# Cross attention and a gated feed-forward layer: the first batch's preparation in another order, three low halves of z on GpSimd, and the last output tile in two halves

## The chip, the cores and the metric

The kernel runs on one core of a Trainium2 chip. The metric is the device time of one execution in microseconds (us); lower is better. Five engines work side by side, each through its own list of instructions in the order written: TensorE (PE; its weight loads are listed as PEld), VectorE (DVE), ScalarE (ACT), GpSimd (POOL) and SyncE (SP), whose list here holds nearly all DMA issues. They wait for each other only through semaphores.

## The reference

```python
def xattn(x, weight):                       # x: 4 x 512 x 512, weight = ctx: 4 x 512 x 512
    xq = quant_dequant_act_1x128(x)         # per row and 128 columns: amax, scale to 448, round to fp8, back
    wq = quant_dequant_weight_128x128(weight)
    return jnp.einsum('emk,enk->emn', xq, wq)
def ffn(x, W1, W2, W3):                     # W1, W3: 2048 x 512, W2: 512 x 2048
    hidden = jax.nn.silu(x @ W1.T) * (x @ W3.T)
    return fwht(hidden) @ W2.T              # fwht: Walsh-Hadamard transform over 2048
x = x + xattn(layernorm(x), ctx)            # layernorm without gain or bias
x = x + ffn(layernorm(x), W1, W2, W3)       # the output
```

## The kernel before

There are four batches (NB) of 512 rows, each four row tiles (TI) of 128; D = 512 is four chunks (KC), H = 2048 sixteen (HC). Values that need more than fp16 are held as a high and a low half, and a product of two such pairs is three matmuls. Each batch has a gate phase (`gate_phase`, 32 groups of 12 matmuls, W1 into `ps_g` and W3 into `ps_u`; z, the second normalised x, is the moving operand in `zt`), while ScalarE applies silu and VectorE multiplies and splits the result into `h_hi` and `h_lo`, and a down phase (`down_phase`, four tiles of 48 matmuls into `ps_d`), after which VectorE adds the result to x (`store`) and SP writes it out. The products of the attention of the next batch (`product`, `side_product`) are slipped between the matmuls of these phases.

Ahead of the first gate phase stands the preparation, which has nothing to hide behind. It consists of these strands:

- *W2*: sixteen tiles are loaded (`load_w2`), turned (`turn_w2`), multiplied by a 128-wide Hadamard matrix (`mix_w2`), with ScalarE copying between (`stage_w2`, `store_w2`); three of four column blocks go through DRAM and back (`write_mixed`, `read_mixed`), one is turned again (`turn_again`, `stage_again`). Sixteen folds (`fold_w2`) finish it; their results are placed by ScalarE (`place_w2`, folds 0 to 11) and VectorE (`place_late`, 12 to 15). Fold f waits for the placing of fold f - 2.
- *x and ctx*: `context_unit` and `x_unit` on VectorE scale the tiles, `round_tile` on GpSimd rounds them, `turn_q` on SP transposes them by DMA.
- *Attention*: main tiles 0, 1 and 3 have twelve products (numbers 0 to 11) through two banks of `ps_x`; VectorE adds each to x (`add_product`). Product n waits for addition n - 2. Tile 2 (SIDE) goes over `ps_g`: `side_product`, `scale_side` on ScalarE, `add_side` on GpSimd.
- *z*: per tile statistics (`y_stats`, VectorE), a root (`root_z`, GpSimd), an offset (`z_offset`, VectorE), the high half (`high_first_z`, ScalarE), z itself in fp32 and then the low half. For tiles 0 and 1 GpSimd makes z and low half (`first_z`), for tiles 2 and 3 VectorE (`last_first_z`, `low_z`). `turn_first_z(i)` on TensorE transposes the high half (s = 0) and the low half (s = 1); `store_first_z` and `store_low_z` copy them into `zt`.
- *W1, W3*: row blocks j are loaded into a ring of four slots, squared for their norm (`norm_w13`, ScalarE), scaled (`scales_w13`), split (`high_w13`, `low_w13`) and transposed by DMA (`turn_w13`); blocks 0 to 2 are done ahead of the gate phase, block j + 3 during its step j.

The first gate phase waits for all of z in `zt`, all folds placed and all additions. The waits of the low halves that the change and the prediction speak of:

```python
def turn_first_z(i):                                    # TensorE, s = 1
    pe.wait_ge(*((first_zlo, i + 1) if i < 2 else (last_zlo, i - 1)))
    if i: pe.wait_ge(zlo_stored, i)
def fold_w2(f):
    if f >= 2: pe.wait_ge(*((w2_placed, f - 1) if f < LATE + 2 else (late_placed, f - LATE - 1)))
def high_first_z(i):                                    # ScalarE
    act.wait_ge(nmz_done, i + 1)
    if i >= 2: act.wait_ge(zlo_turned, i - 1)
```

Of the kernel before, what the change touches and what calls it, by code (L numbers as in the profile page):

```python
# [13 lines left out]
P = 128  # L14
# [30 lines left out]
def xattn_ffn(nc, x, ctx_w, w1, w2, w3, eye32_in, eye16_in, had_in, out):  # L45
# [12 lines left out]
    FIRST_DOWN_MAIN = ((), (1, 3, 5, 7, 9, 11, 13, 15), (1, 3, 5, 7), ())  # L58
# [17 lines left out]
    with ExitStack() as stack:  # L76
# [118 lines left out]
        out_ready = sem("out_ready")  # L195
        sc13_done = sem("sc13_done")
# [32 lines left out]
        down_ready = sem("down_ready")  # L229

# [39 lines left out]
        def _(sp):  # L270
# [69 lines left out]
            for t in range(10):  # L340
# [38 lines left out]
            for b in range(1, NB):  # L379
# [8 lines left out]
                for i in range(TI):  # L388
                    store(b, i)
            for i in range(TI):  # L390
                sp.wait_ge(y_out[i], 16 * NB)

        @block.tensor
        def _(pe):
# [47 lines left out]
            def turn_first_z(i):  # L442
                for s in range(2):
# [5 lines left out]
                    else:  # L449
                        pe.wait_ge(*((first_zlo, i + 1) if i < 2 else (last_zlo, i - 1)))  # L450
# [107 lines left out]

            pe.wait_ge(const_in, 32)
# [4 lines left out]
            for t in range(HC):  # L564
                turn_w2(t)
                if t:
                    mix_w2(t - 1)
            mix_w2(HC - 1)
            product(0, 0)
            turn_again(0)  # L570
            product(0, 1)
            turn_again(1)
            product(0, 2)
            fold_w2(0)
            turn_again(2)
            product(0, 3)
            fold_w2(1)
            side_product(0, 0)
            turn_again(3)
            product(0, 4)  # L580
            fold_w2(2)
            turn_again(4)
            side_product(0, 1)
            product(0, 5)
            fold_w2(3)
            turn_again(5)
            side_product(0, 2)
            product(0, 6)
            side_product(0, 3)
            product(0, 7)  # L590
            fold_w2(4)
            turn_again(6)
            product(0, 8)
            fold_w2(5)
            turn_again(7)
            product(0, 9)
            turn_first_z(0)
            fold_w2(6)
            product(0, 10)
            fold_w2(7)  # L600
            product(0, 11)
            fold_w2(8)
            fold_w2(9)
            fold_w2(10)
            turn_first_z(1)
            fold_w2(11)
            fold_w2(12)
            fold_w2(13)
            turn_first_z(2)
            fold_w2(14)  # L610
            fold_w2(15)
            turn_first_z(3)
            for b in range(NB):
                gate_phase(b)
                down_phase(b)

        @block.scalar
        def _(act):
# [138 lines left out]
            stage_again(1)  # L757
            high_w13(0)
            place_w2(0)
            stage_again(2)  # L760
            place_w2(1)
            scale_side(0, 0)
            stage_again(3)
            place_w2(2)
            stage_again(4)
            scale_side(0, 1)
            place_w2(3)
            stage_again(5)
            high_first_z(0)
            norm_w13(1, junk_first)  # L770
            scale_side(0, 2)
            scale_side(0, 3)
            place_w2(4)
            stage_again(6)
            place_w2(5)
            stage_again(7)
            store_first_z(0)
            place_w2(6)
            place_w2(7)
            high_w13(1)  # L780
            place_w2(8)
            high_first_z(1)
            place_w2(9)
            place_w2(10)
            store_first_z(1)
            place_w2(11)
            high_first_z(2)
            high_first_z(3)
            norm_w13(2, junk_first)
            store_first_z(2)  # L790
# [37 lines left out]
        def _(pool):  # L828
# [24 lines left out]
            def first_z(i, low):  # L853
                k = i % 2
                pool.wait_ge(rootz_done, i + 1)
                nc.gpsimd.tensor_scalar(zb[:, k, :], x_tile(0, i), mv2[:, i, 0:1], rs2[:, i:i + 1], ALU.subtract,
                                        ALU.mult).then_inc(first_zs, 1)
                if low:
                    pool.wait_ge(first_zs, i + 1)
                    pool.wait_ge(zhi_done, i + 1)  # L860
# [490 lines left out]
```

## Time and profile before

| what | us |
|---|---|
| median of three runs | 594.35 (593.23 to 594.72) |
| the profiled execution | 592.47 |
| its span, first to last instruction | 590.7 |
| start of the first gate phase | 71.92 |
| busy time of TensorE, VectorE, ScalarE, GpSimd | 560.6, 353.1, 208.8, 116.0 |

The profile is one execution. A row of the timeline gives the start and the length in us, the engine, the line of the kernel, the operation, output <- input with shapes, and the number of instructions merged in it; in brackets stands how long the engine had idled and what ended that. In a table by stage (windows) each engine has its busy time and its instruction count, PEclk is the clock that TensorE was granted as a share of full speed, and the last two columns are the DMA engines' busy share and rate.

### The profile page before, as it was taken

To read this page: it belongs to the slowest core of one execution; us is meant where nothing else is said; L and a number is where in the kernel's file an instruction comes from. 1 tells how busy PE (TensorE), PEld (TensorE's weight loads), DVE (VectorE), ACT (ScalarE), POOL (GpSimd) and SP (SyncE) were. 2 spreads that over 40 slices of the span, in tenths; PEclk is the share of its full clock that TensorE was granted. 3 is DMA by queue.
4 is the path that set the end of the run, shared out by engine and by line. 5 is a ranking of instruction groups with operands and counts; after the bars stand their busy time and mean duration, and the time that the engine had idled before them with its cause. 6 is when DMAs were issued, how large, how long until landed. Compare 5 with 4: busy or idle time off the path is not lost.

```text
span 590.7 us, 7209 instructions
## 1 busy us (share of the span) xinstructions
PE 560.6 (95%) x2570; PEld 256.3 (43%) x2570; DVE 353.1 (60%) x822; ACT 208.8 (35%) x386; POOL 116.0 (20%) x105
## 2 busy tenths in 40 slices
PE   2886899999999999999999999999999999999997
PEld 1462344443333444444444444444444444444443
DVE  6888889889898467876752187867740122222101
ACT  1786777987645122332230012332130122222000
POOL 1666323213014034420000053410000000000000
PEclk9999999999999999999999999999999999999999
DMA  8899589998401331310012210100031000000000
GB/s 284 217 321 327 105 197 196 210 203 179 115 13 33 90 98 28 89 20 0 1 36 72 76 49 18 28 10 1 1 72 53 18 1 1 1 1 1 19 18 36
DMA packets 85171, 47.82 MB, mean 81 GB/s; under 512 B 65680, under 2 KB 72080, under 8 KB 84880
## 3 DMA queue, kind: packets, MB, share of 16 engines
q1 hardware_dynamic: 78944, 44.22, 29.8%
q10 hardware_dynamic: 6192, 3.15, 1.9%
q8 instruction: 20, 0.33, 0.2%
q14 instruction: 15, 0.12, 0.1%
HBM read 24.28 MB, written 7.34 MB: 54 GB/s over the span
## 4 chain that ended last, share of the span: by engine, by line
PE 72%; DVE 11%; DMA 5%; ACT 4%; issue 3%; SPq 2%; POOL 2%; ACTq 0%; POOLq 0%; DVEq 0%
PE ps_d L546 24%; PE ps_g L494 22%; PE ps_u L494 21%; DVE wn L1073 3%; DMA ring<-in_L_ffn_W_dram 2%; PE ps_x L474 2%; DVE x_sb L1007 1%; DMA qt_x<-qb 1%; DMA w<-in_L_ffn_W_dram 1%; SPq L301 1%; DVE h_lo L1093 1%; PE ps_g L409 1%; DVE ps_d L1086 1%; PE ps_u L439 1%; PE ps_d L400 1%
## 5 line engine op out<-in xcount | busy, mean ns | idle before, releaser
L494 PE MATMUL ps_g<-zt,w 128*128 128x512 f16 x768 | 176.2, 379 | 2.0 <-DMA w<-wn 1.0
L494 PE MATMUL ps_u<-zt,w 128*128 128x512 f16 x768 | 176.2, 379 | 0.8 <-DMA w<-wn 0.7
L546 PE MATMUL ps_d<-w2s,h_hi 128*128 128x512 f16 x512 | 152.3, 379 | 2.1 <-DVE x_sb L1133 1.3
L494 PEld LDWEIGHTS ps_g<-zt,w 128*128 128x128 f16 x768 | 74.8, 98 | 93.2 <-DMA w<-wn 2.6
L494 PEld LDWEIGHTS ps_u<-zt,w 128*128 128x128 f16 x768 | 74.8, 98 | 92.3 <-DMA w<-wn 2.3
L546 PE MATMUL ps_d<-w2s,h_lo 128*128 128x512 f16 x256 | 97.0, 379 | 0.0
L736 ACT CAST h_hi<-ps_d 128x512 f16<-128x512 f32 x64 | 37.3, 583 | 153.7 <-DVE ps_d L1086 153.6
L1086 DVE SCALAR_TENSOR_TENSOR ps_d<-hid,hid_sc,ps_u 128x512 f32<-128x512 f32 x64 | 48.1, 752 | 72.0 <-PE ps_u L494 59.4
L729 ACT ACTIVATE hid<-ps_g,silu_sc 128x512 f32<-128x512 f32 x64 | 43.7, 683 | 97.0 <-PE ps_g L494 97.0
L546 PEld LDWEIGHTS ps_d<-w2s,h_hi 128*128 128x128 f16 x512 | 49.3, 98 | 64.3 <-issue 5.2
L839 POOL TENSOR_TENSOR zb<-zb,mb 128x512 f32<-128x512 f32 x28 | 37.0, 1321 | 148.3 <-DVE mb L951 141.1
L1093 DVE TENSOR_TENSOR h_lo<-ps_d,h_hi 128x512 f16<-128x512 f32 x64 | 44.2, 691 | 35.8 <-ACT h_hi L736 35.7
L1007 DVE SCALAR_TENSOR_TENSOR x_sb<-ps_x,coef,x_sb 128x128 f32<-128x128 f32 x224 | 61.3, 343 | 4.0 <-PE ps_x L474 3.7
L1133 DVE SCALAR_TENSOR_TENSOR x_sb<-ps_d,outmul,x_sb 128x512 f32<-128x512 f32 x16 | 11.9, 748 | 81.0 <-PE ps_d L546 81.0
L546 PEld LDWEIGHTS ps_d<-w2s,h_lo 128*128 128x128 f16 x256 | 25.0, 98 | 30.2
L843 POOL TENSOR_TENSOR qb<-zb,mb 128x512 f16<-128x512 f32 x28 | 35.8, 1278 | 3.8
L870 POOL TENSOR_TENSOR rs<-ve,half 128x1 f32<-128x1 f32 x16 | 9.8, 616 | 100.9 <-DVE ve L1021 100.9
L1073 DVE SCALAR_TENSOR_TENSOR wn<-ring,sc,wn 128x512 f16<-128x512 f32 x32 | 25.7, 843 | 0.9 <-ACT wn L671 0.7
L474 PE MATMUL ps_x<-qt_ctx,qt_x 128*128 128x512 f16 x56 | 21.7, 388 | 3.1 <-DVE x_sb L1007 3.1
L671 ACT ACTIVATE wn<-ring,sc 128x512 f16<-128x512 f32 x32 | 21.3, 716 | 2.0 <-DVE sc L1054 2.0
L692 ACT ACTIVATE zb<-x_sb,nm,rs 128x512 f32<-128x512 f32 x12 | 9.7, 808 | 33.2 <-DVE nm L1026 23.5
L1034 DVE TENSOR_TENSOR hid<-zb,hid 128x512 f16<-128x512 f32 x14 | 9.7, 689 | 16.2 <-ACT hid L694 15.2
(114 smaller groups left out, 409.0 us busy)
## 6 DMA issues: line engine op xcount, KB each, us to landing
ring<-in_L_ffn_W_dram SPq DMA_DIRECT2D x32, 256.0 KB, 3.2
ctx_sb<-in_ctx_dram SPq DMA_DIRECT2D x16, 256.0 KB, 4.0
x_sb<-in_x_dram SPq DMA_DIRECT2D x16, 256.0 KB, 3.9
w<-in_L_ffn_W_dram SPq DMA_DIRECT2D x16, 256.0 KB, 6.6
out_dram<-x_sb SPq DMA_DIRECT2D x16, 256.0 KB, 2.0
w_mixed_dram<-w2s ACTq DMA_DIRECT2D x2, 1024.0 KB, 7.4
w_mixed_dram<-h_hi ACTq DMA_DIRECT2D x1, 1024.0 KB, 8.2
h_lo<-w_mixed_dram SPq DMA_DIRECT2D x1, 1024.0 KB, 7.6
```

Of the source, the lines that this page charges most:

```text
L474: nc.tensor.matmul(ps_x[:, n % 2, :], qt_x[:, kb, i * P:(i + 1) * P], qt_ctx[:, kb, :], start=True, stop=True).then_inc(g_ready, 1)
L494: last = nc.tensor.matmul(bank, w13[:, w, wt, j * P:(j + 1) * P], zt[:, z, :], start=n == 0, stop=n == 3 * KC - 1)
L546: last = nc.tensor.matmul(ps_d[:, i % 2, :], ht[:, at:at + P], cols(w2s_f16, (2 * c + s) * D, D), start=n == 0, stop=n == 3 * HC - 1)
L671: nc.scalar.mul(wn[:, slot(j, w), 0:D], ring[:, slot(j, w), :], cols(sc13, j * 2 + w, 1)).then_inc(w13_hi_done, 1)
L729: nc.scalar.activation(hid[:, j % 2, :], ps_g[:, j % 2, :], ACT.Silu, scale=cols(silu_sc, j, 1)).then_inc(silu_done, 1)
L736: nc.scalar.copy(cols(h_hi, j * S, S), ps_d[:, j % 2, :]).then_inc(hhi_done, 1)
L839: nc.gpsimd.tensor_tensor(v, v, mb[:, k, :], ALU.add).then_inc(pool_step, 1)
L843: nc.gpsimd.tensor_tensor(qb[:, u % 4, :], v, mb[:, k, :], ALU.subtract).then_inc(q_done, 1)
L1007: last = nc.vector.scalar_tensor_tensor(out=y, in0=ps_x[:, n % 2, nb * P:(nb + 1) * P], scalar=cols(coef, (i * KC + kb) * TI + nb, 1), in1 ...
L1073: nc.vector.scalar_tensor_tensor(out=wn[:, s, D:2 * D], in0=ring[:, s, :], scalar=cols(sc13, j * 2 + w, 1), in1=wn[:, s, 0:D], op0=ALU.mul ...
L1086: nc.vector.scalar_tensor_tensor(out=ps_d[:, k, :], in0=hid[:, k, :], scalar=cols(hid_sc, j, 1), in1=ps_u[:, k, :], op0=ALU.mult, op1=ALU. ...
L1093: nc.vector.tensor_tensor(cols(h_lo, j * S, S), ps_d[:, j % 2, :], cols(h_hi, j * S, S), ALU.subtract).then_inc(hlo_done, 1)
```

## The change

On GpSimd `first_z` now makes z and low half for tiles 0, 1 and 2 and comes behind all side additions; VectorE does tile 3 alone, with z in `mb` instead of `zb`. On TensorE products 0 and 1 move in among the W2 steps, the side products and `turn_first_z(0)` move ahead, and more folds stand behind the turns of z. ScalarE and VectorE follow: all twelve additions now come ahead of `low_w13(0)`. On SP two W2 loads go ahead of x tiles 2 and 3; the maxima of x are taken two tiles at a time. In the down phases one product, one statistic and two stores change places. The last tile's 48 matmuls become 96 of half width, into two banks, with two stores and two transfers.

```diff
-    FIRST_DOWN_MAIN = ((), (1, 3, 5, 7, 9, 11, 13, 15), (1, 3, 5, 7), ())
+    FIRST_DOWN_MAIN = ((), (1, 3, 5, 7, 9, 11, 13, 15), (1, 3, 7, 9), ())
 # SP
             def load_x(b):
+                    if b == 0 and i == 2:
+                        load_w2(0)
+                        load_w2(1)
...
+            for s in range(2):
+                sp.wait_ge(*((out_ready, NB * TI) if s else (half_out, 1)))
+                half = slice(s * (D // 2), (s + 1) * (D // 2))
+                sp.dma_start(out_rows[NB * S - P:NB * S, half], x_tile(NB - 1, TI - 1)[:, half]).then_inc(y_out[TI - 1], 16)
 # TensorE
-                        pe.wait_ge(*((first_zlo, i + 1) if i < 2 else (last_zlo, i - 1)))
+                        pe.wait_ge(*((first_zlo, i + 1) if i < TI - 1 else (last_zlo, 1)))
...
+            def last_tile():
+                pe.wait_ge(out_ready, NB * TI - 2)
+                for s, done in ((0, half_ready), (1, down_ready)):
+                    n = 0
+                    for c in range(HC):
+                        at = c * S + (TI - 1) * P
+                        for ht, k in ((h_hi, 0), (h_hi, 1), (h_lo, 0)):
+                            last = nc.tensor.matmul((ps_d[:, 1, 0:D // 2], ps_g[:, 0, 0:D // 2])[s], ht[:, at:at + P],
+                                                    cols(w2s_f16, (2 * c + k) * D + s * (D // 2), D // 2),
+                                                    start=n == 0, stop=n == 3 * HC - 1)
+                            n += 1
+                    last.then_inc(done, 1)
```

The new order of TensorE after the W2 steps (products 0 and 1 stand behind `mix_w2(13)` and `mix_w2(14)`), of ScalarE from `place_w2(0)` and of GpSimd from `root_z(0, 0)`:

```python
# TensorE
mix_w2(15); product 2; turn_again(0); product 3; turn_again(1); product 4; fold 0; turn_again(2)
product 5; side 0; fold 1; product 6; turn_again(3); side 1; product 7; fold 2; product 8; side 2
fold 3; product 9; side 3; fold 4; turn_first_z(0); product 10; fold 5; product 11; folds 6 to 8
turn_first_z(1); folds 9 to 11; turn_first_z(2); folds 12 to 15; turn_first_z(3)
# ScalarE
place 0; high_w13(0); stage_again(2); scale_side 0; place 1; stage_again(3); scale_side 1; place 2
high_first_z(0); scale_side 2; place 3; scale_side 3; place 4; store_first_z(0); norm_w13(1)
place 5 to 7; high_first_z(1); high_w13(1); place 8; store_first_z(1); place 9; high_first_z(2)
place 10, 11; high_first_z(3); store_first_z(2); norm_w13(2); store_first_z(3); high_w13(2)
# GpSimd
root_z 0; add_side 0, 1, 2; root_z 1; add_side 3; first_z(0); root_z 2; first_z(1); root_z 3; first_z(2)
```

```diff
 # VectorE, first batch
-            for i in range(TI):
-                x_max(0, i)
-            x_scales(0, 0, TI)
 # (now x_max 0, 1 and x_scales ahead of context_unit(0, 3); x_max 2, 3 and x_scales behind x_unit(0, 1))
-            for g in range(4):
+            for g in range(12):
                 add_product(0, g)
+                if g == 0:
+                    scales_w13(0)
+                if g in (3, 7):
+                    y_stats(0, g // 4)
                 if g == 5:
                     z_offset(0, 0)
+            z_offset(0, 1)
+            y_stats(0, 2)
+            y_stats(0, 3)
             low_w13(0)
             scales_w13(1)
+            z_offset(0, 2)
+            z_offset(0, 3)
+            last_first_z()
             store_low_z(0)
             low_w13(1)
             store_low_z(1)
+            last_low_z()
             place_late(LATE)
+            store_low_z(2)
             place_late(LATE + 1)
+            scales_w13(2)
             place_late(LATE + 2)
             place_late(LATE + 3)
             store_low_z(3)
 # VectorE, first down phase
-            y_stats(1, 2)
-            store(0, 1)
             for g in range(8, 12):
                 add_product(1, g)
+                if g == 8:
+                    y_stats(1, 2)
                 if g == 9:
                     z_offset(1, 1)
+                    store(0, 1)
 # VectorE, later down phases
+                store(b, 0)
                     if b + 2 < NB:
                         for i in range(TI):
                             context_max(b + 2, i)
-                for i in range(TI):
+                for i in range(1, TI if after else TI - 1):
                     store(b, i)
+            store_last()
...
+            def store_last():
+                for s, bank, ready, done in ((0, ps_d[:, 1, :], half_ready, half_out), (1, ps_g[:, 0, :], down_ready, out_ready)):
+                    dve.wait_ge(ready, 1 if s == 0 else NB * TI)
+                    y = x_tile(NB - 1, TI - 1)[:, s * (D // 2):(s + 1) * (D // 2)]
+                    nc.vector.scalar_tensor_tensor(out=y, in0=bank[:, 0:D // 2], scalar=outmul[:, 0:1], in1=y,
+                                                   op0=ALU.mult, op1=ALU.add).then_inc(done, 1)
```

## Rows read from the trace of the kernel before

**Rows 1.** The page's chain of waits, share of the span by engine.

```profile
PE 72%; DVE 11%; DMA 5%; ACT 4%; issue 3%; SPq 2%; POOL 2%; ACTq 0%; POOLq 0%; DVEq 0%
```

**Rows 2.** Busy time by stage: preparation, down phases of batches 1 and 2.

```profile
0.00:71.92 71.92, 50.51 (x218) 27.91 (x219) 59.33 (x144) 44.93 (x93) 36.24 (x34) 0.98 0.89 255
...
291.45:335.25 43.80, 42.48 (x197) 19.10 (x196) 16.45 (x43) 6.44 (x9) 1.49 (x3) 1.00 0.18 42
...
420.72:463.02 42.30, 42.30 (x197) 19.18 (x196) 14.18 (x39) 6.44 (x9) 1.10 (x2) 1.00 0.18 44
```

**Rows 3.** Timeline of TensorE at the end of the preparation.

```profile
41.10 1.08 PE L439 MATMUL ps_u<-h_lo,had 128*128 128x512 f32 x2
...
54.23 0.40 PE L454 MATMUL ps_d<-eye,hid 128*128 128x128 f16 x4 [2.07 <-POOL hid L861]
...
57.29 0.61 PE L474 MATMUL ps_x<-qt_ctx,qt_x 128*128 128x512 f16 x1 [1.74 <-DVE x_sb L1007]
57.69 1.92 PE L439 MATMUL ps_u<-h_lo,had 128*128 128x512 f32 x2
...
71.92 0.81 PE L494 MATMUL ps_g<-zt,w 128*128 128x512 f16 x3 [0.93 <-DVE zt L1045]
```

**Rows 4.** DMA issues from 29.0 to 29.5 us: KB each, us to landing.

```profile
ring<-in_L_ffn_W_dram SPq DMA_DIRECT2D x1, 256.0 KB, 5.9
```

**Rows 5.** Timeline of ScalarE, 41 to 50 us.

```profile
41.57 1.34 ACT L671 ACTIVATE wn<-ring,sc 128x512 f16<-128x512 f32 x2
42.80 0.57 ACT L643 COPY w2s<-ps_u 128x512 f32<-128x512 f32 x1
...
45.95 1.14 ACT L654 ACTIVATE mb<-ps_g,coef 128x128 f32<-128x128 f32 x4 [1.60 <-PE ps_g L487]
...
49.42 0.86 ACT L702 ACTIVATE hid<-x_sb,nm,rs 128x512 f16<-128x512 f32 x1
```

**Rows 6.** Timeline of GpSimd, 50 to 64 us.

```profile
50.43 2.10 POOL L856 TENSOR_SCALAR zb<-x_sb,mv,rs 128x512 f32<-128x512 f32 x1
52.62 1.56 POOL L861 TENSOR_TENSOR hid<-zb,hid 128x512 f16<-128x512 f32 x1
...
55.81 0.57 POOL L870 TENSOR_TENSOR rs<-ve,half 128x1 f32<-128x1 f32 x1
56.34 1.26 POOL L850 TENSOR_TENSOR x_sb<-x_sb,mb 128x512 f32<-128x512 f32 x1
...
62.79 1.16 POOL L861 TENSOR_TENSOR hid<-zb,hid 128x512 f16<-128x512 f32 x1 [0.70 <-ACT hid L702]
```

**Rows 7.** Timeline of VectorE, 39 to 69 us.

```profile
39.25 1.13 DVE L1007 SCALAR_TENSOR_TENSOR x_sb<-ps_x,coef,x_sb 128x128 f32<-128x128 f32 x4 [0.26 <-PE ps_x L474]
...
51.41 0.69 DVE L1017 BATCH_NORM_STATS2 bn<-x_sb 128x6 f32<-128x512 f32 x1
...
52.42 2.30 DVE L1073 SCALAR_TENSOR_TENSOR wn<-ring,sc,wn 128x512 f16<-128x512 f32 x2
...
62.52 0.41 DVE L1045 COPY zt<-ps_d 128x512 f16<-128x512 f16 x1
...
62.97 1.26 DVE L1040 TENSOR_SCALAR zb<-x_sb,mv,rs 128x512 f32<-128x512 f32 x1
...
68.22 0.54 DVE L1040 TENSOR_SCALAR zb<-x_sb,mv,rs 128x512 f32<-128x512 f32 x1
```

**Rows 8.** Busy time in two stretches of the preparation; granted clock behind POOL's column.

```profile
52.00:57.00 5.00, 1.47 (x9) 0.48 (x6) 4.90 (x13) 3.79 (x11) 4.92 (x5) 1.00 1.03 308
57.00:60.50 3.50, 3.21 (x5) 1.48 (x6) 3.43 (x14) 0.86 (x2) 1.64 (x3) 0.53 0.65 157
```

**Rows 9.** Timeline of TensorE where it waits in two down phases.

```profile
188.54 0.39 PE L474 MATMUL ps_x<-qt_ctx,qt_x 128*128 128x512 f16 x1 [1.34 <-DVE x_sb L1007]
...
314.36 0.60 PE L546 MATMUL ps_d<-w2s,h_hi 128*128 128x512 f16 x2 [1.32 <-DVE x_sb L1133]
```

**Rows 10.** Timeline of VectorE: the last store.

```profile
587.38 0.75 DVE L1133 SCALAR_TENSOR_TENSOR x_sb<-ps_d,outmul,x_sb 128x512 f32<-128x512 f32 x1 [9.61 <-PE ps_d L546]
```

More of the change, by code:

```diff
@@ L195, in xattn_ffn @@
         out_ready = sem("out_ready")
+        half_out = sem("half_out")
         sc13_done = sem("sc13_done")
@@ L229, in xattn_ffn @@
         down_ready = sem("down_ready")
+        half_ready = sem("half_ready")
         pool_step = sem("pool_step")
@@ L339, in _ @@
             load_x(0)
-            for t in range(10):
+            for t in range(2, 10):
                 load_w2(t)
@@ L531, in down_phase @@
                 g, a = (0 if b == 0 else 2 * (HC - G_FROM)), 0
-                for i in range(TI):
+                for i in range(TI - 1 if b == NB - 1 else TI):
                     if b * TI + i >= 2:
@@ L567, in _ @@
                     mix_w2(t - 1)
+                if t >= HC - 2:
+                    product(0, t - HC + 2)
             mix_w2(HC - 1)
-            product(0, 0)
+            product(0, 2)
             turn_again(0)
-            product(0, 1)
+            product(0, 3)
             turn_again(1)
-            product(0, 2)
+            product(0, 4)
             fold_w2(0)
             turn_again(2)
-            product(0, 3)
+            product(0, 5)
+            side_product(0, 0)
             fold_w2(1)
-            side_product(0, 0)
+            product(0, 6)
             turn_again(3)
-            product(0, 4)
+            side_product(0, 1)
+            product(0, 7)
             fold_w2(2)
-            turn_again(4)
-            side_product(0, 1)
-            product(0, 5)
+            product(0, 8)
+            side_product(0, 2)
             fold_w2(3)
-            turn_again(5)
-            side_product(0, 2)
-            product(0, 6)
+            product(0, 9)
             side_product(0, 3)
-            product(0, 7)
             fold_w2(4)
-            turn_again(6)
-            product(0, 8)
+            turn_first_z(0)
+            product(0, 10)
             fold_w2(5)
[L595 to L600, printed above, removed]
             product(0, 11)
-            fold_w2(8)
-            fold_w2(9)
-            fold_w2(10)
+            for f in range(6, 9):
+                fold_w2(f)
             turn_first_z(1)
-            fold_w2(11)
-            fold_w2(12)
-            fold_w2(13)
+            for f in range(9, 12):
+                fold_w2(f)
             turn_first_z(2)
-            fold_w2(14)
-            fold_w2(15)
+            for f in range(12, HC):
+                fold_w2(f)
             turn_first_z(3)
@@ L615, in _ @@
                 down_phase(b)
+            last_tile()
         @block.scalar
@@ L881, in _ @@
             add_side(0, 1)
-            first_z(0, True)
             add_side(0, 2)
@@ L885, in _ @@
             add_side(0, 3)
+            first_z(0)
             root_z(0, 2)
-            first_z(1, True)
+            first_z(1)
             root_z(0, 3)
+            first_z(2)
             block_max(1)
@@ L1203, in _ @@
             store_low_z(3)
-            scales_w13(2)
             low_w13(2)
@@ L1314, in _ @@
                         low_z(b + 1, i)
-                    if b + 2 < NB:
-                        for i in range(TI):
-                            context_max(b + 2, i)
-                for i in range(TI):
+                store(b, 0)
+                if b + 2 < NB:
+                    for i in range(TI):
+                        context_max(b + 2, i)
+                for i in range(1, TI if after else TI - 1):
                     store(b, i)
+            store_last()
 _INS = ["x", "ctx_2048", "L0_ffn_W1", "L0_ffn_W2", "L0_ffn_W3"]
```

85 lines of the change are left out of this document (36 added, 49 removed).

## Prediction

> **What bounds the kernel now.** I read the chain of waits first: TensorE holds 72% of it and VectorE 11% [rows 1], so most of the span is back-to-back matmuls, and only places where TensorE waits can give time back. The busy time by stage says where those are [rows 2]: in the 71.92 us before the first gate phase TensorE is busy for 50.51; the second batch's down phase takes 43.80 where the third batch's, with the same 197 matmuls, takes 42.30. The timeline of TensorE shows the end of the preparation: the first matmul of the gate phase starts at 71.92, 0.93 after its queue ran dry, released by VectorE's copy of the last low half into zt; before that TensorE sat 2.07 waiting for GpSimd's first low half and 1.74 for an addition of VectorE [rows 3]. The gate phase, its weight stream (each later step follows a product of this phase in program order) and all that comes behind move rigidly with that start. So the sum has three terms: how far 71.92 moves, the holes in the down phases, the end.
>
> **The front of the preparation.** Two W2 tiles are loaded ahead of x tiles 2 and 3, so TensorE's sixteen W2 steps can begin up to 1 us sooner. I count nothing: ScalarE's queue stops at its fourteenth staging for the first tiles of W1/W3, whose loads leave SP's queue soon after 29, behind the same transposes as before, and need 5.9 [rows 4], so the steps end where they did. Splitting the maxima of x makes GpSimd start rounding sooner and the transposes of x land 1 to 2 us earlier; this lets the additions on VectorE run on without the side tile's wait, and is used up in the next step. Late x tiles 2 and 3 cost nothing while VectorE's work on context tile 0 covers them; if it does not, about 1 us.
>
> **Up to GpSimd's first low half.** ScalarE is the chain. place_w2(0) follows the first fold, which ended at 42.2 before (41.10 + 1.08, [rows 3]) and now stands behind one more product and the addition that it waits for: I take 42.4, with 41.7 as the least. From there ScalarE has no gap: two high halves of w13 at 1.2 together (the next row starts 1.23 later), four scale_side at 1.0 (1.14 less overlap), four placements and two stagings at 0.5, one high half of z at 0.7 [rows 5]: 1.2 + 4.1 + 3.0 + 0.7 = 9.0, so the fourth scale ends at 51.4. GpSimd adds the third and fourth side pieces with a root between (1.26 + 0.57 + 1.26) and is free at 53.1. Only then does its new order come to first_z(0): 2.10 for z and 1.16 for the low half [rows 6], to 56.4. Before it was 54.18 (52.62 + 1.56).
> Behind that stands TensorE: turn_first_z(0) now comes before product(0, 10). VectorE has no other work there, since low_w13(0) and scales_w13(1), which filled the wait before, come behind all twelve additions. At 1.05 to 1.13 an addition and 1.0 a statistic [rows 7], ten additions and two statistics are done by 52 even if they begin at 39.25 as before. VectorE and TensorE then wait 4 to 6 us.
>
> **From there to the gate phase.** The clock: in 52.00 to 57.00 TensorE was busy for 1.47, and the granted clock of the next 3.50 us was 0.53, the level of 1.2 GHz [rows 8]; a product then took 0.61 and a fold 1.92 instead of 1.08 [rows 3]. TensorE idles longer now, so I take those prices: product 10 ends at 57.6, its addition at 58.7, fold 5 and product 11 at 59.7, the last addition at 60.8. The statistic of the side tile ends at 62.0, the root at 62.6 (0.57), z of tile 1 at 64.7 (2.10), its low half at 66.2 (1.56, the dearer row, since low_w13(0) now runs beside it as it did then), the root of tile 3 at 66.8, z of tile 2 at 68.9 [rows 6].
> VectorE computes z of tile 3 after that root, while GpSimd works. The same instruction took 0.54 alone and 1.26 when it began under a GpSimd operation that ended at 63.95 (62.79 + 1.16); it ended 0.28 behind it, at 64.23 [rows 6, 7]. So I let it end at 68.9 + 0.3 = 69.2. store_low_z(0) stands behind it and takes 0.4 [rows 7]: 69.6. turn_first_z(1) waits for it, and behind it on TensorE queue folds 9 to 11: fold 9 at 70.8, place_w2(9) 71.3, then on ScalarE z's third high half 72.1, GpSimd's third low half 73.3, turn_first_z(2) 73.6. Four folds (0.9 each, where two stood there before), then the last placement on VectorE, the turn and the copy of the last low half, 0.7 and 0.4: I take 4.7 for all, so 78.2. norm_w13(2) ends about 2 us earlier and the transposes of w13's first tiles land near 71, so these are covered, but no longer by much. **Term: +6.3.**
> Bounds: 1.7 less if the clock stays up, 1.7 less if z of tile 3 isn't held, 0.4 if the low half takes 1.16, 0.7 with the earliest fold: together +1.8. With a second spell of the low clock at folds 9 to 11 (+1.3) and a late x tile (+0.5): +8.1.
>
> On the hold: the row shows it for a GpSimd operation on two tensors; here it is z's, on one. The Trainium skill (SBUF — State Buffer, "Who interferes with whom") states that VectorE in its two-port modes and GpSimd share one port pair, and that the one that starts second waits out the whole instruction, whatever its kind. By that the term stays +6.3; by the row's kind alone it would be +4.6. No row here shows the one-tensor case.
>
> **Down phases.** In the first, TensorE waited 1.34 for an addition in its third tile [rows 9], which stood on VectorE behind a statistic and store(0, 1). Now store comes after the next addition, and the product stands two steps (1.3 us) later; its bank's addition can then be done in time: −1.3. store(0, 1) ends still some 4 us before the fourth tile needs it. In the second, store(1, 0) stood behind four context maxima and TensorE waited 1.32 [rows 9]; with store first the hole goes: −1.5, the difference of the two windows [rows 2]. The maxima are wanted only in the next gate phase. Without these covers each gain is 0.
>
> **End.** The last tile runs as two halves of 256 columns. Four matmuls of 128 columns, each with its own weights, took 0.40 [rows 3], so 96 weight loads hide under half-width matmuls and TensorE's time stays. VectorE's last store shrinks from 0.75 [rows 10] towards 0.28, a quarter-width piece (1.13 for four, [rows 7]): −0.3 between them; the last transfer is half as large: 0 to −0.3, I take −0.1. **−0.4**; bounds 0 and −0.7.
>
> **Sum.** 6.3 − 1.3 − 1.5 − 0.4 = +3.1. The profiled execution took 592.47 (span 590.7 and 1.8 around it), 1.88 below the median of 594.35: 592.5 + 3.1 = 595.6 as a profile, **597.4** against the median. 0.3%, 1.78 us, is about what a measurement of this kernel can tell from no change.
>
> **Rivals.** *Neither hold nor clock bites:* VectorE gets in first, TensorE stays at 2.4 GHz. The term is about +2.5 and the time 593.6; any term from +1.4 to +5.0 lies within 0.3% of before. For it: the first transposes behind the 2.07 wait still ran at 0.40 [rows 3]. Against it: the later 1.74 was followed by the dip. The skill's rule above speaks against half of it. *Faster:* the first low half is not late. The place is GpSimd's queue between the fourth side piece and first_z(0); if the side products run early enough that this low half is there by 51, when VectorE asks for product 10, the 5.4 and the low clock's 1.7 fall away, the term is −0.8 and the time 590.3. It decides at a low half 3.1 earlier than I have it, at 53.3: there the sum is 0. For it: the side tile's transpose starts over 2 us sooner. Against it: ScalarE's gapless 9.0 needs the first fold near 39. *Front later:* product(0, 0) now stands among the W2 steps and waits for a transpose; it would add up to 0.7 and is in the upper bound.
>
> **Chances.** Forecast (596.1 to 600.5) 0.50, more than that 0.02; within 0.3%, 0.28; faster 0.20. The likeliest's own range is 595.8 to 599.2. Two in ten are left out by 590.5 to 600.
>
> **What would show it.** Right: GpSimd's first low half ends near 56, TensorE and VectorE are idle 4 to 6 us just before it, the granted clock is low behind it, z of tile 3 on VectorE is stretched, the gate phase starts near 78; no hole in the down phases' third tiles. Wrong: a first low half before 53, or a gate phase starting before 75.

## The result, and the profile after

The changed kernel took **603.64 us** (median of 4, 602.58 to 605.24), the kernel before 594.11 on the same chip: ratio **1.0161 [1.0134, 1.0188]**. Slower, as forecast, but by 9.5 us instead of 3.1, and outside the range. The profiled execution took 605.24 (span 603.4), the longest of the four.

First the busy time by stage; the columns are those of [rows 2], with the granted clock behind GpSimd's. The preparation, and batch 1's down phase:

```profile
0.00:87.87 87.87, 55.98 (x219) 31.49 (x220) 56.45 (x149) 45.93 (x94) 38.47 (x36) 0.88 0.73 208
306.18:348.48 42.30, 42.30 (x197) 19.17 (x196) 16.46 (x43) 6.44 (x9) 1.50 (x3) 1.00 0.22 44
```

The gate phase starts at 87.87 instead of 71.92, 15.95 later. Span less start is 515.53 where it was 518.78: what follows gave back 3.25. The down phase went from 43.80 to 42.30 [rows 2]; the waits of 1.34 and 1.32 in the third tiles [rows 9] have no counterpart. So everything lost was lost ahead of the gate phase. The two traces overstate it: their spans differ by 12.7, the medians by 9.5, so by the medians the stretch ahead of the gate phase lost about 12.8 (9.5 + 3.25, an estimate). TensorE there, its three long waits and the start of the gate phase [rows 3]:

```profile
42.17 0.58 PE L483 MATMUL ps_x<-qt_ctx,qt_x 128*128 128x512 f16 x1 [6.14 <-DMA qt_x<-qb]
42.55 1.06 PE L409 MATMUL ps_d<-eye,w 128*128 128x128 f32 x4
...
45.54 1.91 PE L422 MATMUL ps_g<-had,h_lo 128*128 128x128 f32 x8
...
49.56 1.09 PE L448 MATMUL ps_u<-h_lo,had 128*128 128x512 f32 x2
...
64.72 0.61 PE L463 MATMUL ps_d<-eye,hid 128*128 128x128 f16 x4 [6.75 <-POOL hid L874]
...
76.17 0.58 PE L463 MATMUL ps_d<-eye,hid 128*128 128x128 f16 x4 [4.62 <-DVE zt L1063]
76.55 5.38 PE L448 MATMUL ps_u<-x_sb,had 128*128 128x512 f32 x6
...
87.87 1.46 PE L503 MATMUL ps_g<-zt,w 128*128 128x512 f16 x6 [0.71 <-DVE zt L1063]
```

Product (0, 0), now between two W2 steps, waited 6.14 for the transpose of x tile 0, and the last W2 mix ended at 47.45; before, it ended at 39.00. The other two are the wait for GpSimd's first low half and one for VectorE's copy store_low_z(0). Behind each, the clock; the lower level (1.2 GHz) reads 0.50:

```profile
42.00:49.00 7.00, 6.51 (x29) 5.59 (x30) 3.74 (x16) 1.88 (x4) 0.00 (x0) 0.60 1.18 315
65.00:68.00 3.00, 3.00 (x9) 1.60 (x7) 1.20 (x5) 0.51 (x1) 0.00 (x0) 0.50 0.00 0
76.00:82.00 6.00, 5.83 (x15) 2.55 (x16) 1.68 (x4) 1.91 (x4) 1.89 (x2) 0.52 0.37 88
```

Why product (0, 0) waited is in SyncE's queue. The columns are start, time to issue, transfer:

```profile
28.94 1.95 SPq L315 DMA_TRANSPOSE qt_ctx<-qb  x1
30.94 1.75 SPq L352 DMA_DIRECT2D eye<-in_eye_dram  x1
32.73 1.38 SPq L299 DMA_DIRECT2D ring<-in_L_ffn_W_dram  x2
34.15 5.17 SPq L315 DMA_TRANSPOSE qt_x<-qb  x2
```

Context tile 3's transpose left at 28.94 (before: 27.20), x tile 0's at 34.15 (32.21), and that one landed 7.9 later, at 42.0 (4.8 later, at 37.0). Behind the first wait, the timelines of ScalarE (first placement, last scale), of GpSimd (z and low half of tiles 0 and 2) and of VectorE (addition 10, z of tile 3, the copy, the last store) [rows 5 to 7]:

```profile
50.68 0.59 ACT L659 COPY w2s<-ps_u 128x512 f32<-128x512 f32 x1 [0.55 <-PE ps_u L448]
...
58.48 1.29 ACT L670 ACTIVATE mb<-ps_g,coef 128x128 f32<-128x128 f32 x4
```

```profile
61.32 2.11 POOL L870 TENSOR_SCALAR zb<-x_sb,mv,rs 128x512 f32<-128x512 f32 x1
63.51 1.15 POOL L874 TENSOR_TENSOR hid<-zb,hid 128x512 f16<-128x512 f32 x1
...
74.66 2.07 POOL L870 TENSOR_SCALAR zb<-x_sb,mv,rs 128x512 f32<-128x512 f32 x1
80.05 1.16 POOL L874 TENSOR_TENSOR hid<-zb,hid 128x512 f16<-128x512 f32 x1 [3.33 <-ACT hid L718]
```

```profile
65.79 1.13 DVE L1021 SCALAR_TENSOR_TENSOR x_sb<-ps_x,coef,x_sb 128x128 f32<-128x128 f32 x4 [6.93 <-PE ps_x L483]
...
74.69 0.21 DVE L1040 TENSOR_SCALAR nm<-mv,rs 128x1 f32<-128x1 f32 x1 [1.33 <-POOL rs L883]
74.82 0.87 DVE L1053 TENSOR_SCALAR mb<-x_sb,mv,rs 128x512 f32<-128x512 f32 x1
75.61 0.41 DVE L1063 COPY zt<-ps_d 128x512 f16<-128x512 f16 x1
...
600.73 0.48 DVE L1158 SCALAR_TENSOR_TENSOR x_sb<-ps_g,outmul,x_sb 128x256 f32<-128x256 f32 x1 [4.76 <-PE ps_g L576]
```

The last line is the tail: 0.48 where the whole-width store took 0.75 [rows 10].

### The profile page after: what moved, and what is told of

The parts are those of the page before. It is cut to its first block, busy times and chain, and to the rows that moved or that the text cites. A ratio compares the mean times of both kernels' runs of the same rounds, so it can differ in the third digit from the quotient of the medians.

```text
span 603.4 us, 7313 instructions
## 1 busy us (share of the span) xinstructions
PE 565.7 (94%) x2618; PEld 264.9 (44%) x2618; DVE 349.9 (58%) x825; ACT 209.5 (35%) x386; POOL 118.4 (20%) x107
## 4 chain that ended last, share of the span: by engine, by line
PE 76%; DVE 10%; ACT 4%; DMA 3%; issue 3%; POOL 3%; SPq 1%; ACTq 0%; POOLq 0%; DVEq 0%
PE ps_d L555 25%; PE ps_g L503 21%; PE ps_u L503 21%; DVE wn L1091 2%; PE ps_x L483 2%; PE ps_u L448 2%; DMA qt_x<-qb 1%; DMA w<-in_L_ffn_W_dram 1%; DVE ps_d L1104 1%; DVE h_lo L1111 1%; PE ps_g L576 1%; PE ps_d L576 1%; DMA ring<-in_L_ffn_W_dram 1%; PE ps_g L418 1%; ACT wn L687 1%
## 5 line engine op out<-in xcount | busy, mean ns | idle before, releaser
L555 PE MATMUL ps_d<-w2s,h_hi 128*128 128x512 f16 x480 | 142.7, 379 | 1.2 <-DVE w2s L1116 0.6
L555 PE MATMUL ps_d<-w2s,h_lo 128*128 128x512 f16 x240 | 90.9, 379 | 0.0
L555 PEld LDWEIGHTS ps_d<-w2s,h_hi 128*128 128x128 f16 x480 | 46.2, 98 | 59.5 <-issue 4.7
L555 PEld LDWEIGHTS ps_d<-w2s,h_lo 128*128 128x128 f16 x240 | 23.5, 98 | 28.3
L679 ACT ACTIVATE h_hi<-ring 128x512 f16<-128x512 f32 x26 | 16.3, 625 | 6.3 <-DMA ring<-in_L_ffn_W_dram 5.8
```

Source lines behind the costliest of these rows:

```text
L555: last = nc.tensor.matmul(ps_d[:, i % 2, :], ht[:, at:at + P], cols(w2s_f16, (2 * c + s) * D, D), start=n == 0, stop=n == 3 * HC - 1)
```

## The experiments

Three kernels that share the changed front (e4, e6, e10) came to product (0, 0) at 41.35 to 41.58 and not 42.17, so the after trace is some 0.7 late there, and single gate starts are read to about 0.8. Times of one group were taken on one chip beside the kernel before (593.65 to 594.33 there). "Product" is the start of product (0, 0), "W2" the end of the last W2 mix, "gate" the start of the gate phase.

| kernel | product | W2 | gate | median us | ratio to before [95%] |
|---|---|---|---|---|---|
| before | 38.83 | 39.00 | 71.92 | 594.11 | |
| after | 42.17 | 47.45 | 87.87 | 603.64 | 1.0161 [1.0134, 1.0188] |
| e1 before + down, tail | 39.30 | 39.46 | 72.64 | **589.76** | 0.9934 [0.9914, 0.9955] |
| e2 after, products behind W2 | 41.46 | 41.61 | 83.82 | 601.40 | 1.0134 [1.0100, 1.0168] |
| e3 after, maxima back | 39.46 | 44.74 | 85.09 | 602.29 | 1.0134 [1.0090, 1.0177] |
| e4 after, z 0 turned later | 41.35 | 46.55 | 83.73 | 599.85 | 1.0105 [1.0079, 1.0131] |
| e5 e2 + e3 + e4 | 41.28 | 41.49 | 82.16 | 597.66 | 1.0068 [1.0043, 1.0093] |
| e6 after, GpSimd's z 0 earlier | 41.48 | 46.68 | 83.08 | 599.93 | 1.0106 [1.0087, 1.0125] |
| e7 before + products in W2 | 38.61 | 41.42 | 72.70 | 594.29 | 1.0006 [0.9988, 1.0023] |
| e8 e5 + e6 | 41.50 | 41.60 | 78.99 | 594.91 | 1.0022 [1.0004, 1.0040] |
| e9 before + load order | 40.52 | 39.47 | 73.06 | 593.48 | 0.9997 [0.9985, 1.0009] |
| e10 after, copy moved up | 41.58 | 46.73 | 84.07 | 600.63 | 1.0113 [1.0095, 1.0130] |
| e11 e8 + e10 | 39.88 | 40.09 | 75.28 | 591.17 | 0.9948 [0.9928, 0.9968] |
| e12 e11, load order back | 39.73 | 39.89 | 73.95 | 591.35 | 0.9962 [0.9946, 0.9978] |
| e13 before + maxima | 41.60 | 41.31 | 74.56 | 595.15 | 1.0014 [0.9996, 1.0033] |
| e14 before + maxima + products | 41.24 | 45.84 | 77.14 | 599.10 | 1.0075 [1.0046, 1.0105] |
| e15 e14 + load order | 40.78 | 45.23 | 76.44 | 598.46 | 1.0067 [1.0045, 1.0089] |
| e16 after, maxima, loads back | 36.62 | 39.79 | 80.15 | 598.66 | 1.0071 [1.0038, 1.0104] |
| e17 after, W1/W3 loads earlier | 40.82 | 46.09 | 85.30 | 601.88 | 1.0133 [1.0116, 1.0151] |
| e18 e1, W1/W3 loads earlier | 38.63 | 38.80 | 71.42 | 591.60 | 0.9966 [0.9952, 0.9979] |

### e1: only what lies behind the preparation

The kernel before with the hunks of the down phases and of the last tile.

```diff
-    FIRST_DOWN_MAIN = ((), (1, 3, 5, 7, 9, 11, 13, 15), (1, 3, 5, 7), ())
+    FIRST_DOWN_MAIN = ((), (1, 3, 5, 7, 9, 11, 13, 15), (1, 3, 7, 9), ())
...
+            store_last()
```

> The kernel before with only the changes behind the preparation: the three moved waits of the down phases, and the last tile in two halves. Theory T (the change lost about 12.7 us net, all of it and 3.2 more ahead of the gate phase; what follows gave back 3.2): gate phase at 71.9 as before, time 594.1 - 3.2 = 590.9. Rival (part of the loss lies in the later phases, covered by a shift that the windows do not separate): 592.5 or more.

The start of its gate phase on TensorE, batch 1's down phase by stage, and VectorE's last store:

```profile
72.64 2.53 PE L500 MATMUL ps_g<-zt,w 128*128 128x512 f16 x11 [0.93 <-DVE zt L1066]
```

```profile
290.78:333.08 42.30, 42.30 (x197) 19.17 (x196) 16.46 (x43) 6.44 (x9) 1.50 (x3) 1.00 0.21 44
```

```profile
585.33 0.48 DVE L1161 SCALAR_TENSOR_TENSOR x_sb<-ps_g,outmul,x_sb 128x256 f32<-128x256 f32 x1 [4.76 <-PE ps_g L573]
```

589.76: -4.2 by the medians (-5.1 to -2.7 by the interval), and -3.42 by the traces (span less gate start, 515.36 against 518.78). This part is a gain of its own. Its median is the lowest of all these kernels, though the intervals of e11, e12 and e18 overlap with its own.

### The front: e2, e3, e7, e9, e13, e14, e15, e16

e2 and e3 undo one edit each of the changed kernel:

```diff
# e2 (TensorE)
-                if t >= HC - 2:
-                    product(0, t - HC + 2)
             mix_w2(HC - 1)
+            product(0, 0)
+            product(0, 1)
# e3 (VectorE)
-            x_max(0, 0)
-            x_max(0, 1)
-            x_scales(0, 0, 2)
             context_unit(0, 3)
+            for i in range(TI):
+                x_max(0, i)
+            x_scales(0, 0, TI)
...
-            x_max(0, 2)
-            x_max(0, 3)
-            x_scales(0, 2, 2)
```

> The changed kernel with products 0 and 1 taken out of the loop over the W2 tiles and put behind the last W2 mix, everything else as changed. Theory T (TensorE stood at product 0 behind the late transpose of x tile 0, and the last W2 steps and the folds stood behind it): the W2 steps end near 39 to 41 instead of 47.3, product 0 follows once the transposes land (about 42), the W2 folds, whose chain over ScalarE is free earlier, start some 1 to 2 us sooner; gate phase at 83 to 86, time 599 to 602. Rival R1 (the transposes are late of themselves, and whatever stands in the queue waits for them): gate phase unmoved within 1 us, time 603 to 604. Rival R2 (all of it is the wait for GpSimd's first low half): gate phase unmoved too, since that chain starts with the additions of the products.

> The changed kernel with VectorE's order of the four x maxima, the scales and context unit 3 as in the kernel before; products 0 and 1 stay in the W2 loop. R1 (the transposes of x tile 0 are late since GpSimd's rounding of context tile 3 moved behind the x maxima, and SyncE's queue of DMA issues with it): the rounding runs at 22.8 to 25.4 again, the transpose of x tile 0 lands at 37 to 39 instead of 42, the W2 steps end near 41, the folds start near 45, gate phase at 80 to 82, time 596 to 598. Rival (competition on the DMA rings, not the order, makes the transpose slow): it lands at 41 or later again and the time stays at 602 to 604.

e2 moved the gate phase by 4.05 (some 0.7 of it the late trace), and its median came out as its theory had it, though its interval overlaps with that of the changed kernel. e3 missed R1: the transpose landed at 39.3, but the gate phase came only 2.8 earlier, at 85.09 and not 80 to 82, and the times spread too widely (598.19 to 603.95) to tell it from the changed kernel. The parts alone on the kernel before:

```diff
# e7 (TensorE)
+                if t >= HC - 2:
+                    product(0, t - HC + 2)
             mix_w2(HC - 1)
-            product(0, 0)
...
-            product(0, 1)
# e9 (SyncE)
             def load_x(b):
                 for i in range(TI):
+                    if b == 0 and i == 2:
+                        load_w2(0)
+                        load_w2(1)
...
-            for t in range(10):
+            for t in range(2, 10):
# e13: the hunk of e3, the other way, and block_scales behind x_unit(0, 3); e14: e7 + e13; e15: e7 + e9 + e13
```

> The kernel before with one edit: products 0 and 1 inside the loop over the W2 tiles, as the change has them. Theory T (the place in the queue costs only as long as the transpose of x tile 0 is late, and with the old order on VectorE it lands at 37.0, some 2 us behind the point where TensorE comes to the product): TensorE waits 2 to 3 us there, W2 steps end at 39.5 to 41.5 instead of 38.8, gate phase 0 to 2 us later, time 594 to 596.5. Rival R3 (the place alone makes the 6 us hole, whatever the other engines' order): W2 steps end at 44 or later, gate phase 4 or more later, time 598 or more.

> The kernel before with one edit: the loads of W2 tiles 0 and 1 issued ahead of x tiles 2 and 3, as the change has them. Theory L (with the earlier W2 tiles the second write of the mixed W2, 1 MB, starts at about 27 instead of 28.1, and so ahead of four small transfers of SyncE's queue, which then take longer to issue and to land): the first tiles of W1 and W3 are late for ScalarE (a wait near 2 us before the sums of squares, none in the kernel before), W2 steps end at 40 to 41.5 instead of 38.8, gate phase 1 to 2.5 later, time 595 to 596.5. Rival (the load order alone is harmless; only VectorE's new order makes SyncE late): W2 steps end by 39.3, time 593 to 594.5.

> The kernel before with one edit: VectorE's order of the maxima of x, their scales and context unit 3 as the change has it. Theory J (the lateness needs two edits together: late transposes, and a product in TensorE's queue that waits for them): the rounding of context tile 3 on GpSimd moves 3 later, the transpose of x tile 0 lands at 39 to 41.5, ScalarE waits 1 to 2.5 for the first tiles of W1 and W3, W2 steps end at 40 to 41.5, gate phase at 72.5 to 74.5, time 594 to 596. Rival A (the split maxima alone are the cause): gate phase at 76 or later, time 597 or more.

> The kernel before with two edits: the maxima as in e13 and products 0 and 1 in the W2 loop as in e7. Theory J: TensorE waits 4 to 6 at product 0, W2 steps end at 45 to 47, gate phase at 75 to 79, time 597 to 601. Rival A: as e13 within 1 us. Rival B (it takes the load order too): gate phase below 74.5, time below 596.

> The kernel before with the whole front of the change: load order, maxima, products 0 and 1 in the W2 loop; everything behind the W2 steps as before. Theory J: TensorE waits 5 to 6.5 at product 0 as in the changed kernel, W2 steps end at 46 to 47.5, gate phase at 76 to 80, time 598 to 602. Rival C (the order of before behind the front has slack enough to hide it, as it hid e7 and e9): gate phase at 75 or earlier, time 597 or less.

TensorE's wait at product (0, 0) in e7, e13 and e14:

```profile
38.61 0.38 PE L474 MATMUL ps_x<-qt_ctx,qt_x 128*128 128x512 f16 x1 [2.60 <-DMA qt_x<-qb]
```

```profile
41.60 0.38 PE L474 MATMUL ps_x<-qt_ctx,qt_x 128*128 128x512 f16 x1 [0.30 <-DMA qt_x<-qb]
```

```profile
41.24 0.59 PE L474 MATMUL ps_x<-qt_ctx,qt_x 128*128 128x512 f16 x1 [6.63 <-DMA qt_x<-qb]
```

Shown: the products in the W2 loop alone cost nothing that can be measured, nor does the load order, and the maxima alone at most 0.3%. Products and maxima together cost 4.8 us (2.7 to 6.2), and the load order adds nothing to that (TensorE's wait was 6.63 in e14, above the 4 to 6 expected, and 4.40 in e15, below its 5 to 6.5). In e13 the transpose is as late (41.5), but only the product waits for it, behind the W2 steps; in e14 the last W2 steps stand behind the waiting product. Theory L of e9 was half right: the transfers slowed (ScalarE waited 1.25 for its weights, the transpose took 7.6 and landed at 40.3) and the time did not.

e16 puts the maxima (with block_scales, one VectorE operation of 0.91) and the load order of the changed kernel back and leaves the products in the loop: the front as the prediction had pictured it, all behind as changed.

> The changed kernel with the maxima and the load order as before and the products left in the W2 loop: the front as the prediction had it, all behind it as changed. The prediction's own steps: transpose of x tile 0 near 37 to 38.5, first fold ends at 43 to 45.5, GpSimd's first low half 14 behind that, gate phase 36 to 37 behind it, at 79 to 82.5, time 595.5 to 599.5. Rival (the load order does not matter, the maxima alone do): as e3, product 0 at 39.5, gate phase near 85, time 600 to 602.5.

TensorE in it, at the same places as above:

```profile
36.62 0.38 PE L480 MATMUL ps_x<-qt_ctx,qt_x 128*128 128x512 f16 x1
...
42.79 1.02 PE L445 MATMUL ps_u<-h_lo,had 128*128 128x512 f32 x2
...
58.30 0.61 PE L460 MATMUL ps_d<-eye,hid 128*128 128x128 f16 x4 [6.26 <-POOL hid L871]
...
80.15 2.75 PE L500 MATMUL ps_g<-zt,w 128*128 128x512 f16 x12 [0.72 <-DVE zt L1060]
```

Product (0, 0) no longer waits, the first fold ends at 43.81, the low half at 58.24, the gate phase starts at 80.15; 598.66, 5.0 below the changed kernel. That is the price of the late front. The load order may have a part in it: with the maxima alone put back (e3) product (0, 0) still waited 5.15. Over all twenty traces the transpose landed at 40.7 to 42.0 where the maxima are as changed (nine), at 38.4 to 41.4 where only the load order is (five), and at 36.5 to 39.1 where neither is (six). How much of the 5.0 belongs to the load order was not measured.

### Behind the front: e4, e6, e10, e5, e8, e11, e12

One call moved in each:

```diff
# e4 (TensorE)
-            turn_first_z(0)
             product(0, 10)
             fold_w2(5)
             product(0, 11)
+            turn_first_z(0)
# e6 (GpSimd)
             add_side(0, 1)
+            first_z(0)
             add_side(0, 2)
             root_z(0, 1)
             add_side(0, 3)
-            first_z(0)
# e10 (VectorE)
             scales_w13(1)
+            store_low_z(0)
             z_offset(0, 2)
             z_offset(0, 3)
             last_first_z()
-            store_low_z(0)
```

> The changed kernel with one call moved in TensorE's order: the transposes of z tile 0 behind product 11 instead of behind W2 fold 4. Theory T (TensorE stood 6.8 us there, and two products and fold 5 that were ready stood behind it): additions 10 and 11 run before the low half of tile 0 is there, the stretch at half clock at 65 to 68 goes, gate phase at 81 to 84, time 597.5 to 600.5. Rival (the chain over GpSimd to the third tile's low half sets the end whatever TensorE does meanwhile): additions end sooner but gate phase no more than 1 us earlier, time 602.5 to 604.

> The changed kernel with one call moved in GpSimd's order: z of tile 0 and its low half behind the second side addition (where the kernel before had it) instead of behind the fourth. Theory T (of TensorE's 6.8 us in front of z tile 0 most is GpSimd's order, two side additions that themselves wait for ScalarE): low half of tile 0 at about 60.7 instead of 64.7, TensorE's wait there 2.5 to 3.5, gate phase 3 to 4 us earlier, near 84, time 599 to 601. Rival (GpSimd's later tiles set the end): gate phase within 1 us of 87.9, time 602.5 to 604.

> The changed kernel with one call moved in VectorE's order: the copy of the first low half's transpose into zt (store_low_z(0)) ahead of the last two offsets and z of tile 3 instead of behind them. Theory V (TensorE's 4.6 us in front of the low half of z tile 1 are that copy, which stands behind two offsets that wait for GpSimd's roots, the second of them behind z and the low half of tile 1): TensorE runs on when GpSimd's second low half is there, at 74.1 instead of 76.2, gate phase 1.5 to 2.5 earlier, time 601 to 602. Rival (the chain of z on GpSimd sets the end): gate phase within 0.5, time 603 to 604.

TensorE in e4, e6 and e10, at the wait that each aims at:

```profile
64.29 0.61 PE L463 MATMUL ps_d<-eye,hid 128*128 128x128 f16 x4 [4.86 <-POOL hid L874]
```

```profile
59.99 0.53 PE L463 MATMUL ps_d<-eye,hid 128*128 128x128 f16 x4 [2.80 <-POOL hid L874]
```

```profile
73.41 0.40 PE L463 MATMUL ps_d<-eye,hid 128*128 128x128 f16 x4 [2.80 <-POOL hid L874]
```

By the medians -3.8, -3.7 and -3.0; from product (0, 0) to the gate phase 42.38, 41.60 and 42.49 where the changed kernel needs 45.70. So all three waits lay on the path. In e10 the releaser changed too: with the copy out of the way, GpSimd's second low half is what ends last. e4's expectation missed on one point: the half clock behind the wait stayed.

Together (e5 is e2 + e3 + e4; e8 adds e6; e11 adds e10; e12 also puts the load order back):

> The changed kernel with three edits of the first batch's preparation undone together: products 0 and 1 behind the W2 loop (as in e2), VectorE's order of the maxima as before (as in e3), the transposes of z tile 0 behind product 11 (as in e4). GpSimd's three low halves, the load order and the order of the folds stay as changed. Theory T (two independent holes: the front, some 8 us, and the wait for GpSimd's first low half, 4 us): transpose of x tile 0 lands near 39, W2 steps end at 39 to 40, first W2 fold ends at 43 to 45, gate phase at 74 to 77, time 590 to 593.5. Rival (the serial chain of z tiles on GpSimd is the bound by itself, and what is won ahead of it is lost in front of it): low half of tile 2 no earlier than in e4 less 2, gate phase at 80 or later, time 595.5 or more.

> The edits of e5 and of e6 together. Theory T: low half of z tile 0 at 53 to 56, no wait for it on TensorE over 2 us, gate phase at 71 to 75, time 587 to 592. Rival (serial chain on GpSimd): as for e5, gate phase at 79 or later, time 595 or more.

> The edits of e8 and of e10 together (products 0 and 1, maxima, transposes and GpSimd's z of tile 0 in the places they had before; the copy of the first low half moved up). Theory V: the 5.0 us before the low half of z tile 1 shrink to 3, gate phase 1.5 to 2.5 earlier than e8's 79.0, time 592 to 593.5. Rival: gate phase 78.5 to 79.5, time 594.5 to 595.5.

> e11 with the load order of the kernel before as well. Theory L: W2 steps end at 38.8 to 39.5 instead of 41.3, the transpose of x tile 0 lands by 38, all that follows 2 to 2.5 earlier than in e11, gate phase at 73.5 to 75.5, time 589.5 to 591.5. Rival (load order harmless): W2 steps end at 41 again, time as e11 within 0.7.

e5 came out at its rival's gate phase and time (82.16, 597.66), with GpSimd's late z 0 and VectorE's late copy still in it. e8 came within 0.1 of its rival's (78.99 and 594.91 for 79 and 595), and its trace named the rest: 4.97 at the low half of tile 1, released by the copy of the first, which stood behind z of tile 3.

```profile
67.38 0.59 PE L463 MATMUL ps_d<-eye,hid 128*128 128x128 f16 x4 [4.97 <-DVE zt L1063]
```

Moving it (e11) took 3.7 off the median, more than theory V had. In the traces the stretch from product (0, 0) to the gate phase shrank by 2.1 (37.49 to 35.40), as theory V had it; another 1.6 lies ahead of product (0, 0), where nothing was moved. e11 is faster than the kernel before, but its gate phase starts at 75.28 and not at 71.92: the new order of the preparation still loses there, and the gain is the one of e1, behind it. e12's gate phase (73.95) and time (591.35) lie within theory L's ranges, but e11 had come out as fast: the gate phase is 1.3 earlier, the time no lower, so the load order shows no price here.

### Why the transposes are late: e17, e18

Over the kernels run so far x tile 0's transpose landed 7.7 to 10.3 behind the issue of the two weight loads ahead of it in SyncE's queue. e17 issues those loads ahead of context tile 3's transpose in the changed kernel, e18 in e1.

```diff
             for u in range(TI):
+                if u == TI - 1:
+                    for w in range(2):
+                        load_w13(0, w)
                 turn_q(0, u)
...
-            for w in range(2):
-                load_w13(0, w)
```

> The changed kernel with the loads of the first tiles of W1 and W3 (2 x 256 KB) issued ahead of context tile 3's transpose instead of behind it; nothing else moved, so the rounding on GpSimd stays as late as in the changed kernel. Theory Q (the transposes of x stand behind those loads, which SyncE's queue issued at 32.7 since context tile 3 came ahead of them): the loads go out near 27.4, ScalarE's wait for them goes, the transpose of x tile 0, issued at 32 to 33.5, lands 3.5 to 5.5 later, at 36.5 to 39; W2 steps end at 40 to 42, gate phase at 80 to 83, time 598 to 600.5. Rival (the transpose is slow by itself, from the other traffic of that stretch): it lands at 40.5 or later, W2 steps end at 45 or later, time 602 to 604.

> The kernel of e1 (before, with the moves in the down phases and the last tile in halves) with the same two loads issued ahead of context tile 3's transpose. Theory Q: in e1 TensorE waits 1.5 at side product 0 for a later transpose of x; with the loads out of the way 0.5 to 1.5 of it go, gate phase at 71 to 72, time 588.3 to 589.5. Rival: the wait stays, time 589.5 to 590.5.

SyncE's queue in e17:

```profile
27.30 0.91 SPq L299 DMA_DIRECT2D ring<-in_L_ffn_W_dram  x2
28.89 2.31 SPq L315 DMA_TRANSPOSE qt_ctx<-qb  x1
...
32.13 3.33 SPq L315 DMA_TRANSPOSE qt_x<-qb  x2
```

Theory Q fell. The loads left at 27.30, the transpose at 32.13, and it still landed 8.6 later, at 40.7. e18 gained nothing: the wait stayed (1.52, and 1.48 in e1), and its median lies above e1's. What goes with it over all twenty traces is how context tile 3's transpose stands to ScalarE's second write of mixed W2 (1 MB, issued at 26.6 to 28.8): issued 0.9 or more ahead of it, x tile 0's transpose took 3.5 to 6.5 (before, e7, e12, e16); within 0.5 of it, 5.4 to 8.6 (seven kernels); 0.6 or more behind, 6.7 to 8.6 (nine, the changed kernel among them). No run moved the write alone, so whether it is the cause stays open.

## Why the prediction was wrong, step by step

- **The front of the preparation** is the step that failed. "I count nothing", "the steps end where they did" and transposes "1 to 2 us earlier" were: last W2 mix at 47.45 instead of 39.00, transpose at 42.0 instead of 37.0. I looked at when GpSimd starts rounding x (28.88, 0.6 earlier than before) and not at context tile 3, whose rounding the new order puts behind two maxima (26.29 instead of 22.80) and whose transpose stands ahead of ScalarE's weights and of x in SyncE's queue. My reason for the steps' end, the weights of W1 and W3, did not hold either: they left SyncE at 32.7, not "soon after 29", and ScalarE waited 2.47 for them. So the first fold ended at 50.65 and not at 42.4. With the transpose at 36.5 (e16) the kernel took 598.66, inside the range of the forecast: the late front is what carried the time out of it. Why the transpose itself took 7.9 instead of 4.8 stays open (e17).
- *Front later*, the rival that named the wait at product (0, 0), had the mechanism and the wrong size: up to 0.7, measured 6.14, with 5.0 on the time (e16). I wrote that the upper bound holds this 0.7, but 6.3 + 1.3 + 0.5 make the 8.1 without it. With the transpose where it was before, its estimate was fair: e7 costs 0.5, within the noise.
- **Up to GpSimd's first low half** was right in its length. Fold end to low half: forecast 14.0 (42.4 to 56.4), measured 14.0 (50.65 to 64.66), with ScalarE's chain at 9.1 (50.7 to 59.8) for my 9.0; TensorE's idle 6.75 for my 4 to 6. The fold's end itself was too early by about 1.4 even with the front undisturbed (43.81 in e16).
- **From there to the gate phase**: 21.8 forecast, 23.2 measured, 21.9 in e16. Inside it two errors partly cancel. The last addition came 4.4 behind the low half, as forecast, at half clock as forecast. The hold did not come (below): store_low_z(0) ended 11.4 behind the low half, not 13.2. But folds 9 to 11 ran at half clock (5.38 for the three), the second spell that I had only in the upper bound, and from the third low half to the gate phase it was 6.7 for my 4.9 (by its own parts 73.6 + 4.7 the forecast start is 78.3, not 78.2). **The term** of +6.3 was measured at +15.95: 8.25 more from the late first fold and 1.4 more behind the low half. By the medians it is about 12.8. In e16 it is +8.2, by the medians about 7.6 (598.66 less 594.33, and 3.25 behind).
- **On the hold**: VectorE's z of tile 3 began 0.16 behind GpSimd's z of tile 2 and ended at 75.69, 1.04 before it: 0.87 instead of 0.54 alone [rows 7], and 0.87 or 0.88 in all twelve traces in which GpSimd makes three tiles. By the Trainium skill's rule (SBUF — State Buffer, "Who interferes with whom"), if it applies to this pair, it would have ended behind 76.73. The measurement decides: for one-tensor operations as these there was no such hold, the delay was 0.33 or 0.34.
- **Down phases**: -1.5 in the second exactly (43.80 to 42.30), and no wait in the first one's third tile. **End**: store 0.48 for 0.75. Together -2.8 and -0.4 forecast, -3.25 in the after trace, and -3.42 in e1's.
- Of the rivals, *Neither hold nor clock bites* was right on the hold and fell with the clock at 0.50 behind the 6.75 wait; *Faster* fell with that wait.

## What to carry to other kernels

An instruction moved up in an in-order queue to fill a gap waits there for its operand, and all that stands behind it waits too: two edits that each cost at most 0.3% alone cost 4.8 us together (e14). When work is reordered on one engine, follow what is pushed back, not only what is pulled forward, through each queue that it feeds. And look for copies that free a buffer behind an instruction that waits for a slower engine: one such copy, moved up, was worth 3.0 us by the medians (e10). Last, measure the parts of a change apart: here one part (e1) was worth 4.2 us, and the rest hid it.

## What the runs showed of the hardware

- The same DMA transpose of a 128x512 tile took 3.5 to 8.6 us from issue to landing over the twenty traces, at the same size each time. The longer ones tended to come behind a 1 MB write of ScalarE's queue (above); the cause is not shown. The issue of a small transfer (32 KB) on SyncE took 0.58 before and 1.75 after.
- VectorE's z of a tile (one tensor, per-row scalars) took 0.54 alone. Begun 0.16 to 0.18 behind GpSimd's like operation (2.07 or 2.08) it took 0.87 or 0.88 in all twelve traces, and was not held to that one's end. Begun 0.18 to 0.20 behind GpSimd's low half, an operation on two tensors (1.16), it took 1.25 or 1.26 and ended behind it (before, e7, e14, e15, e18). Begun 0.24 ahead of that operation it kept its 0.54, and GpSimd's took 1.31 (e1, e9, e13).
- The granted clock was low behind each of the three waits of 4.6 us and more in the after trace (0.60, 0.50, 0.52), and a turn behind a shorter wait ran at full speed in e10 and e12 (0.40 for four behind 2.80 and 2.99) and not in e6 and e11 (0.53 behind 2.80, 0.61 behind 2.98).
